# First image's region sums taken from normalised rows, index words read ahead of a wait, deferred rows' loads on other regions

### What does this kernel compute?

```python
x = x + conv(_gn(x), qkv_w, qkv_b, lepe_w, lepe_b, out_w, out_b)   # x: (8, 56, 56, 256) f32

# _gn: group norm, 32 groups of 8 channels, statistics per image
# conv, N_WIN = 7, TOPK = 4, HEADS = 8, rs = (8, 8):
qkv = jnp.einsum('nchw,oc->nohw', xc, qkv_w) + qkv_b[None, :, None, None]
q, k, v = jnp.split(qkv, 3, axis=1)
q_r = pool(q)                      # mean of each of the 49 regions of 8x8 tokens
k_r = pool(k)
a_r = q_r @ k_r                    # 49 x 49 affinities
_, idx_r = jax.lax.top_k(a_r, TOPK)
# each region's 64 queries attend to the 4 x 64 keys and values of its 4 chosen regions
attn = softmax(einsum('bhnqd,bhnkd->bhnqk', qs * SCALE, key_g))
out = einsum('bhnqk,bhnkd->bhnqd', attn, val_g)
out = out + depthwise_conv3x3(v, lepe_w) + lepe_b
out = jnp.einsum('nchw,oc->nohw', out, out_w) + out_b[None, :, None, None]
```

### What was edited?

Three things are changed. For the first image, VectorE takes only the moments of the seven raw rows, and the region sums are taken by `normal_sums` from the normalised rows, behind all `normalize` calls; region means and affinities of that image move from behind V rows 1 and 2 to behind V rows 4 and 5. In `gather_keys` the 28 register words are loaded before the wait for the image's last keys. The loads of deferred rows of the tail are issued at other regions: the first three `x` rows of a step at regions 4, 5, 6 of the step ahead rather than all at region 6, and the fourth and fifth deferred row of step TAIL+5 (both loads) at regions 0 and 1 of step TAIL+4 rather than of TAIL+5.

```diff
--- before.py
+++ after.py
@@ -89,7 +89,7 @@
         yield from (("v", n, 0), ("v", n, 1))
         if n:
             yield from (("vt", n - 1, 0), ("vt", n - 1, 1))
-        if n == 1:
+        if n == 4:
             yield "rm", 0, 0
     yield from (("vt", LAST, 0), ("vt", LAST, 1), ("q", 0, 0), ("q", 0, 1))
     for n in range(NWIN):
@@ -265,6 +265,9 @@
 
         def free(kind, n, k):
             return chunk_free[place[kind, n, k][0]]
+
+        def x_reads(n):
+            return KC * (n + 1) if n < NWIN else KC * NWIN + 2 * KC * (n - NWIN + 1)
 
         def wait_x(eng, n):
             eng.wait_ge(x_loaded[n % X_RING], 16 * (n // X_RING + 1))
@@ -371,10 +374,11 @@
                 b = r // NREG
                 if r % NREG == 0:
                     pool.wait_ge(idx_in, 16 * (b + 1))
+                if r % NWIN in GROUPS:
+                    key_regions.update(chosen(mybir.EngineType.Pool, r, GROUPS[r % NWIN]))
+                if r % NREG == 0:
                     wait_taken(pool, "k", b * NWIN + LAST, 0)
                     wait_taken(pool, "k", b * NWIN + LAST, 1)
-                if r % NWIN in GROUPS:
-                    key_regions.update(chosen(mybir.EngineType.Pool, r, GROUPS[r % NWIN]))
                 reg = key_regions.pop(r)
                 if r >= K_SLOTS:
                     pool.wait_ge(scores_done, r - K_SLOTS + 1)
@@ -437,7 +441,7 @@
 
             def normalize(n, k):
                 pool.wait_ge(scale_ready, n // NWIN + 1)
-                pool.wait_ge(x_read, 2 * KC * (n + 1))
+                pool.wait_ge(x_read, x_reads(n))
                 row = xn[:, k, n % X_RING, :]
                 pool.tensor_scalar(row, row, rstd[:, k:k + 1], shift[:, k:k + 1], ALU.mult, ALU.add
                                    ).then_inc(row_normed, 1)
@@ -550,12 +554,13 @@
 
                     if rc >= 3 and late_rows(s + 1)[rc - 3:rc - 2] and rc < 6:
                         load_late(late_rows(s + 1)[rc - 3])
-                    elif rc == 6:
-                        for g in late_rows(s + 1)[:3]:
+                    elif rc < 2:
+                        for g in (late_rows(TAIL + 5) if s == TAIL + 4 else late_rows(s) if s == TAIL + 6 else [])[
+                                rc + 3:rc + 4]:
+                            load_late(g)
                             load_late_x(g)
-                    elif rc < 2 and late_rows(s)[rc + 3:rc + 4]:
-                        load_late(late_rows(s)[rc + 3])
-                        load_late_x(late_rows(s)[rc + 3])
+                    if rc >= 4 and late_rows(s + 1)[rc - 4:rc - 3]:
+                        load_late_x(late_rows(s + 1)[rc - 4])
 
         @block.scalar
         def _(act):
@@ -768,13 +773,20 @@
                 if not is_row(n):
                     return
                 dve.wait_ge(scale_ready, n // NWIN + 1)
-                dve.wait_ge(x_read, 2 * KC * (n + 1))
+                dve.wait_ge(x_read, x_reads(n))
                 row = xn[:, k, n % X_RING, :]
                 dve.tensor_scalar(row, row, rstd[:, k:k + 1], shift[:, k:k + 1], ALU.mult, ALU.add
                                   ).then_inc(early_normed, 1)
 
+            def normal_sums(n, k):
+                dve.wait_ge(early_normed, KC * n + k + 1)
+                ins = dve.tensor_reduce(xn_sum[:, k, n * NWIN:(n + 1) * NWIN],
+                                        xn[:, k, n, :].rearrange("p (r g c) -> p g r c", r=RS, g=NWIN), AX.XY, ALU.add)
+                if n == LAST and k == KC - 1:
+                    ins.then_inc(sums_ready, 1)
+
             def image_stats(b):
-                dve.wait_ge(x_read, 2 * KC * (NWIN * (b + 1) - 1) + KC)
+                dve.wait_ge(x_read, x_reads(NWIN * (b + 1) - 2) + KC)
                 for k in range(KC):
                     last = dve.bn_aggr(mv[:, k, :], stats[:, k, :, :])
                 last.then_inc(mean_done, 1)
@@ -871,13 +883,16 @@
                 image_scale(b)
 
             for n in range(NWIN):
-                row_stats(n)
+                x_moments(n, 0)
+                x_moments(n, 1)
             prepare()
             image_constants(0)
             for n in range(NWIN):
                 normalize(n, 0)
                 normalize(n, 1)
-            image_sums(0)
+            for n in range(NWIN):
+                normal_sums(n, 0)
+                normal_sums(n, 1)
             row_stats(NWIN)
             row_stats(NWIN + 1)
             affinity_out(0)
@@ -1143,9 +1158,9 @@
                 if n:
                     turn_v(n - 1, 0)
                     turn_v(n - 1, 1)
-                if n == 1:
+                if n == 4:
                     region_means(0, 0, 2 * KC)
-                elif n == 2:
+                elif n == 5:
                     affinities(0)
             turn_v(LAST, 0)
             turn_v(LAST, 1)
```

### What does the profiler show before the change?

How to read it: one execution, slowest core, us unless ns; L and a number is a source line. 1 busy time by engine, 2 the same in 40 slices (tenths; PEclk the granted TensorE clock), 3 DMA queues, 4 the chain that set the end, 5 groups by cost and what they waited for, 6 DMA issues and landing times.

```text
span 1753.4 us, 76313 instructions
## 1 busy us (share of the span) xinstructions
PE 1692.8 (97%) x26568; PEld 1368.0 (78%) x26568; DVE 1524.4 (87%) x3329; ACT 1460.4 (83%) x4793; POOL 1155.3 (66%) x2548
## 2 busy tenths in 40 slices
PE   4999999999999999999999999999999999999997
PEld 4878887877878778778778778787778887777775
DVE  6578989898898899988998898989988888899984
ACT  1488888888888888888888888888888888888775
POOL 3256666677666766776767676667766666577773
PEclk9999999999999999999999999999999999999999
DMA  5323434344443444343444443434443334466574
GB/s 187 90 83 112 146 109 142 113 137 125 124 131 118 133 130 132 120 136 116 136 122 132 126 135 115 140 105 147 124 124 104 112 107 124 132 196 209 179 238 162
DMA packets 164649, 234.61 MB, mean 134 GB/s; under 512 B 19232, under 2 KB 146912, under 8 KB 164272
## 3 DMA queue, kind: packets, MB, share of 16 engines
q1 hardware_dynamic: 141408, 129.71, 25.4%
q0 software_dynamic: 22864, 100.02, 17.2%
HBM read 166.80 MB, written 62.85 MB: 131 GB/s over the span
## 4 chain that ended last, share of the span: by engine, by line
PE 64%; ACT 18%; DVE 12%; issue 4%; DMA 1%; SPq 0%; POOL 0%; POOLq 0%; ACTq 0%; DVEq 0%
PE chunk_bank L1011 17%; ACT probs L617 14%; PE pt_bank L1111 13%; PE s_bank L1098 13%; PE o_bank L1125 8%; DVE neg_max L840 6%; PE chunk_bank L1025 6%; DVE lepe L737 4%; PE chunk_bank L1053 2%; ACT probs_t L624 2%; PE o_bank L1135 1%; PE s_bank L1011 1%; ACT v_stage L589 1%; PE chunk_bank L1073 1%; ACT q_all L598 1%
## 5 line engine op out<-in xcount | busy, mean ns | idle before, releaser
L617 ACT ACTIVATE probs<-s_bank,neg_max 128x256 f32<-128x256 f32 x1568 | 738.1, 483 | 158.0 <-DVE neg_max L840 157.7
L840 DVE TENSOR_REDUCE neg_max<-s_bank 128x2 f32<-128x512 f32 x784 | 505.9, 685 | 135.7 <-PE s_bank L1098 134.0
L737 DVE SCALAR_TENSOR_TENSOR lepe<-v_band,taps,lepe 128x448 f32<-128x448 f32 x896 | 610.4, 726 | 0.0
L382 POOL COPY k_sel<-k_all 128x128 f32 x1568 | 409.9, 304 | 283.6 <-PE s_bank L1098 268.6
L1011 PE MATMUL chunk_bank<-xn,wqkv 128*128 128x224 f32 x2544 | 570.3, 356 | 2.5 <-DVE xn L773 2.5
L624 ACT COPY probs_t<-pt_bank 128x512 f32<-128x512 f32 x784 | 466.2, 595 | 62.9 <-PE pt_bank L1111 62.8
L1111 PE MATMUL pt_bank<-ident,probs 128*128 128x128 f32 x3136 | 493.1, 280 | 0.1
L1011 PEld LDWEIGHTS chunk_bank<-xn,wqkv 128*128 128x128 f32 x2544 | 442.1, 192 | 9.1 <-DVE xn L773 2.6
L1111 PEld LDWEIGHTS pt_bank<-ident,probs 128*128 128x128 f32 x3136 | 359.0, 141 | 52.9 <-ACT probs_t L624 0.8
L393 POOL TENSOR_TENSOR lepe<-o_norm,lepe 128x128 f32<-128x128 f32 x392 | 248.2, 633 | 158.4 <-DVE o_norm L858 157.0
L617 ACT ACTIVATION_READ_ACCUMULATOR probs<-s_bank,neg_max 128x1 f32 x1568 | 332.2, 212 | 0.0
(11 more groups left out here) (77 smaller groups left out, 1304.3 us busy)
## 6 DMA issues: line engine op xcount, KB each, us to landing
v_sel<-v_dram SPq DMA_DIRECT2D x1568, 64.0 KB
xn<-x_dram POOLq DMA_DIRECT2D x56, 448.0 KB, 4.8
v_dram<-v_stage SPq DMA_DIRECT2D x112, 224.0 KB
resid<-x_dram POOLq DMA_DIRECT2D x31, 448.0 KB, 4.2
out_dram<-resid POOLq DMA_DIRECT2D x31, 448.0 KB
spill<-lepe POOLq DMA_DIRECT2D x25, 448.0 KB, 3.6
xn<-spill POOLq DMA_DIRECT2D x25, 448.0 KB, 6.5
resid<-x_dram POOLq DMA_DIRECT2D x25, 224.0 KB, 3.3
```

The lines of the kernel that those rows point to most:

```text
L382: last = pool.tensor_copy(k_sel[:, r % K_SLOTS, :, RT * j:RT * (j + 1)], k_all[:, b % 2, :, bass.ds(reg[j] * RT, RT)])
L617: act.activation(probs[:, u, :], s_bank[:, u, 0:KEYS], ACT.Exp, bias=neg_max[:, r % 2, u:u + 1], accum_out=denom[:, r % 2, u:u + 1]).then_ ...
L737: ins = dve.scalar_tensor_tensor(row, v_band[:, n % BANDS, k, t // 3:t // 3 + RS, t % 3:t % 3 + W], taps[:, k, t:t + 1], row, ALU.mult, AL ...
L840: dve.tensor_reduce(neg_max[:, r % 2, 2 * hf:2 * hf + 2], s_bank[:, 2 * hf:2 * hf + 2, 0:KEYS], AX.X, ALU.max, negate=True).then_inc(max_d ...
```

### How fast was the old version?

| | before |
|---|---|
| median of 3 runs | 1750.57 us |
| the profiled execution | 1755.16 us |
| its span | 1753.4 us |
| PE busy | 1692.8 us (97%) |
| DVE busy | 1524.4 us (87%) |
| ACT busy | 1460.4 us (83%) |
| POOL busy | 1155.3 us (66%) |
| shares of the chain that ended last | PE 64%, ACT 18%, DVE 12%, issue 4%, DMA 1% |
| the chain's first V projection begins at | 26.53 us |
| granted TensorE clock, 80 to 90 us, 90 to 100 us | 0.79, 0.87 |
| granted TensorE clock, 1650 to 1700 us, 1700 to 1753 us | 0.97, 0.95 |
| a 16-matmul piece of the projections in the chain (L1011) | 3.03 us |

### What did the forecast say?

TensorE is busy for 97% of the span, so time can come only from its stops. Sums 3.6, words 2.0, clock 0.5 and tail 3.0 make 9.1 us off 1750.57 us: 1741.5 us predicted, range 1738 to 1746.

### What happened to the run time?

The edit hardly moved the run time (-0.3%).

| | before | after |
|---|---|---|
| median of 14 runs each | 1752.21 us | 1747.05 us |
| lowest and highest | 1749.65 to 1757.15 | 1745.51 to 1750.76 |
| ratio | | 0.997, 95% interval 0.9962 to 0.9978 |
| the profiled execution | 1755.16 us | 1748.50 us |
| its span | 1753.4 us | 1746.7 us |

The change is worth 5.2 us (the interval: 3.9 to 6.7), where 9.1 us were forecast, and 1747.05 us lies above the forecast range of 1738 to 1746. With more runs the kernel before also came out 1.6 us above the 1750.57 us that the forecast started from; 5.2 us taken off that start would have been 1745.4 us, inside the range.

A forecast was written before the change was run, and what follows sets the result against it.

The forecast's parts named there:

- the tail: Late value gather beside a burst of deferred loads: spreading them returns the 2 us stop and some 1 us of clock.
- the sums: Prologue: first image's region sums moved behind the normalisation, off TensorE's path; net gain 3.6 us.
- the earlier start of the V projections: Prologue: without the sums five rows end up to 5.3 us earlier, held to about 4.7 us by the last row's landing.
- What is given back: Prologue: affinities come about 6.9 us later, VectorE's 10.76 us slack shrinks, and TensorE waits about 1 us.
- the words: Chain between last keys and first gather: 1.98 us of register-word loading goes, gaining 2.0 us; later images unchanged.
- the clock: Lower clock behind the stop before the first scores may go: up to 2 us more, counted at a quarter, 0.5 us.

The follow-up runs named there:

- Q ahead of the scores: Kernel before with the 16 matmuls of row 1's Q put ahead of the first scores instead of behind them: 1752.98 against 1752.11 us, ratio 1.0002.
- the three second profiles: Repeat profiles of the kernels with the register words alone, the whole change and the sums alone; region 0 ended at 98.37, 93.06 and 97.63 us.

### Why was the prediction right in direction and wrong in size?

**The main cause.** The kernel is faster because its prologue ends earlier, and no run shows anything else: the region sums no longer hold up the first image's moments, the register words are loaded ahead of a wait, and TensorE's clock no longer drops behind its stop. With the moved sums and the early register words but the tail's loads as before, the kernel took 1747.03 us (ratio 0.9967 to the kernel before), and with everything 1747.05 us (ratio 0.997 in its own runs). With the tail's loads moved and nothing else it took 1752.16 against 1752.44 us, ratio 1.0004. In the traces region 0, the first of the 392 regions of attention, ends at 94.27 instead of 100.25 us, 6.0 us earlier.

**The step that failed: the tail, 3.0 us.** The prediction read one stop of TensorE of 1.99 us for a late gather of values, and 1.07 us for a group that takes 0.65 us, as a cost of the burst of deferred loads, to be had back by spreading them. Spreading them brought nothing: the ratio was 1.0004 with that part alone (0.9995 to 1.0013), and 1747.05 against 1747.03 us with and without it on top of the rest. Nor was that stop fixed in size. With the tail's instructions as in the kernel before, seven profiles of kernels that differ only in the prologue show 2.0, 2.5, 2.9, 0, 0.6, 0 and 3.1 us of such waits, 1.6 us on average; with the loads spread, four show 1.1, 2.1, 3.7 and 2.8 us. The moved loads don't lower the demand either: the same bytes go through the same 16 DMA engines. From 1634 to 1679 us their busy share was 0.67 on average before and 0.80 after. The windows of that stretch, before and then after:

```profile
1634.00:1679.00 45.00, 44.30 (x722) 34.26 (x721) 42.91 (x91) 36.18 (x128) 35.15 (x76) 1.00 0.67 212
```

```profile
1634.00:1679.00 45.00, 42.24 (x708) 32.40 (x707) 42.08 (x87) 35.93 (x125) 38.53 (x81) 1.00 0.80 256
```

In the kernel before, the stretch ahead of its stop had 0.74:

```profile
1660.00:1686.00 26.00, 24.16 (x406) 18.39 (x406) 24.42 (x53) 20.55 (x73) 20.68 (x48) 1.00 0.74 236
```

By the Trainium skill, DMA: Bandwidth & Descriptors, section "Issuing engines are not separate DMA queues", transfers that different engines issue end up on the same 16 DMA engines and interleave; the waits for SyncE's gathers behind GpSimd's loads agree with that. By that reading a shift of some loads by a few regions moves the collision and doesn't end it, as measured. What does set these waits stays open, for half of the delay was not transfer at all: in the kernel before, the 9.06 us of the late gather stand behind 8.04 us in which SyncE's queue issued gathers and loaded 28 register words for 2.18 us. No run moved those words or issued the gathers earlier.

**Right in mechanism, one term too large: the sums, 3.6 us forecast, 1.55 us at the last keys in this pair of traces and 2.4 us on average.** The term that was mis-sized is the earlier start of the V projections. It was put at 4.7 us and is 3.30 us (23.23 for 26.53 us), because VectorE, freed of the sums, now waits for every row, and the moments of the last one started only at 16.78 us. Over all profiles it is 3.7 us: 23.24 us on average in the six with moved sums and 26.90 us in the five without. What is given back was put at 1.1 us and is 1.75 us in this pair, but 1.3 us on average (from the first V projection to the last keys' matmuls 56.46 and 55.20 us). Of this, 1.15 us is TensorE waiting for the second image's statistics, which the prediction named and all six profiles show (1.15 or 1.16 us), and 0.26 us is the group mean's own piece on the chain (0.38 for 0.12 us). The remaining 0.33 us of the pair is in the first 16 matmuls (5.88 for 5.55 us) and is chance: they took 4.71 to 6.10 us in the eleven profiles, with no order by kernel. With the sums alone the kernel took 1750.51 against 1752.44 us, ratio 0.9990.

**Right: the words, 2.0 us.** The stop ahead of the first scores went from 4.20 to 2.13 us, and the first scores start 3.62 us earlier, 2.07 us more than the last keys. Alone this took 1750.60 against 1752.44 us, ratio 0.9994 (0.9985 to 1.0003). As forecast, later images gain nothing that shows: from region 0 to region 343 the changed kernel took 1446.9 us, within the 1445.7 to 1448.2 us of all eleven profiles.

**Underrated: the clock, 0.5 us forecast, 2.4 us in this pair of traces and 1.4 to 2.4 us over the profiles.** The prediction gave the recovery up to 2 us and counted it at a quarter. Between the first scores and the end of region 0 the trace after gains another 2.36 us (5.98 minus 3.62): the first scores take 0.69 instead of 1.16 us and the 16 matmuls behind them 3.29 instead of 5.19 us, while the granted clock is 1.00, the level of 2.4 GHz, where it was 0.50, the level of 1.2 GHz. That stretch takes 10.28 us in all three profiles whose clock holds and 11.7 to 12.6 us in the six that drop there, so the kernel before, whose clock was lowest (0.66 on average from 85 to 95 us, 0.83 in the other five), overstates the gain. The clock's cost was also seen apart: with 16 matmuls moved from behind the first scores to ahead of them in the changed kernel, TensorE stood for 2.00 us at another place, the clock fell to 0.50, and region 0 ended 2.6 us later although the first scores began at the same time. That kernel took 1749.33 us, ratio 0.9981, and some 0.8 of the 1.9 to 2.3 us that it lost are the scores held back by the moved matmuls.

The clock is also the likely reason why the parts don't add up. Against an average of 99.85 us for the three kernels without either part (the kernel before, with the tail's loads moved, and with Q ahead of the scores), region 0 ends 2.4 us earlier with the sums alone and 1.7 us with the words alone (two profiles each), but 6.0 us earlier with both (three profiles). Each part alone leaves the drop in place, both together avoid it.

What decides the drop is not settled. It isn't the length of the stop ahead of the first scores alone: with the words alone that stop was 2.16 and 2.17 us and the clock fell in both profiles, with both parts it was 2.12 or 2.13 us and the clock held in all three. Nor is it the stop of 1.15 us at 71 us, which the kernel with the sums alone has as well (1.16 us), and its clock fell in both profiles; only that stop and the shorter one together go with a clock that holds. The Trainium skill, TensorE: Matmul & The Clock Gate, section "Part 1: The HAM clock gate (the "warmup" mystery)", says that the monitor behind the gate runs free of the kernel, and that the number of slow matmuls at a kernel's start varies with its phase. The traces show a like variation behind a stop: the 16 matmuls behind the scores took between 4.28 and 5.19 us in the six profiles that dropped with Q in its place. The phase itself can't be seen in any run here. But the drop kept to the kernel in the three second profiles, and the average granted clock of whole runs is 0.9985 and 0.9983 in the two kernels whose profiles hold it and 0.9966 to 0.9976 in the six whose profiles drop, which speaks for more than chance.

**The sum.** Forecast: 3.6 + 2.0 + 0.5 + 3.0 = 9.1 us. Found in this pair of traces: 1.55 + 2.07 + 2.36 + 0 = 6.0 us, and 5.2 us (3.9 to 6.7) in the medians. For the prologue the forecast of 6.1 us came out by luck, by errors that cancel (sums too high, clock too low), and the tail's term of 3 us was not there. The split between sums and clock is good to about 1 us, since the prologue of one and the same kernel varied by 1.2 us. Behind region 0 the changed kernel's trace loses 1.1 us in the body and gains 1.7 us in the tail, and the eleven profiles spread by 2.5 and 4.4 us there, so these two figures can't be told from the noise of single executions. The time also lies above the range because the kernel before measured 1752.21 us in more runs, where the forecast started from 1750.57.

### What carries over to other kernels?

A wait for a DMA that the profile shows once, at one place, may be one execution's: before it enters a sum, look whether a second profile has it at the same place and size, since here the same tail instructions waited between 0 and 3.1 us. Follow the chain ahead of it as well, for the transfer may have been issued late: here 8.04 us of a queue's issues stood ahead of the 9.06 us of transfer. A start in the prologue is no firmer from one profile, as it varied by over 1 us here. Work that is moved behind a dependency shortens the start by what the next limit allows, here the landing of the rows, and is charged again at the next place where its engine had slack; read both off the timeline before the sum. And a stop of TensorE can have a second price, the low clock behind it (1.4 to 2.4 us here), which two fixes removed together when neither did alone.

### What did the runs show that was not expected?

- The clock's drop moves with the stops. With 16 matmuls put into the stop of 4.2 us, the stop behind the scores became 1.99 us, and the clock, 1.00 from 84 to 90 us, averaged 0.53 from 90 to 96 us. The time stayed (ratio 1.0002).
- No profile shows the prologue's gain being lost behind it. 6.0 us at region 0 are 4.9 us at region 343 in one pair of traces, and the kernels' bodies differ by 2.5 us at most over 1446 us, with no trend by prologue.
- The prologue of one kernel varies by over 1 us: region 0 of the changed kernel ended at 94.27 us in one profile and at 93.06 us in the other. In the second the last keys were copied at 80.69 instead of 81.90 us, the first V projections began 0.34 us earlier, and their first 16 matmuls took 5.02 instead of 5.88 us.
- Register words cost on SyncE's queue too: 28 of them took 2.18 us in the tail of the kernel before, ahead of the late gather, and 1.98 us on GpSimd's queue in the prologue.
